# Head sums over 128 moving columns, the blank fill ahead of the weights, and re-planned call lists, in a kernel of convolutional attention, linear attention and a mixture of experts

## The edit

1. **Head sums.** The moving operand has 128 columns, of which 8 are set. A new tile HZ (128 x 8 x 248, f32) is zero except for 8 columns in the middle of each of its 8 parts; a slice that slides over it puts the 8 columns where tile t of image j belongs. All matmuls of an image add to one group of 128 columns in PSUM. POOL fills HZ behind the pad.
2. **Warming.** 22 matmuls of ONES with ONES (65 x 128, bf16) stand first on PE.
3. **Start loads.** WC and VEC are issued by ACT's queue. XT of image 0 has a semaphore of its own, for which only conv_add(0) waits.
4. **Fill and weights.** pad lies in the first columns of W13's tile. The fill is issued behind the image loads, and W13 and W2 behind a wait on SP for the whole fill.
5. **Order.** New call lists on PE, ACT, DVE and POOL.

The diff, without the call lists:

```diff
+        pad = W13[:, 0:CAP // P * ROW].rearrange("p (k d) -> p k d", d=ROW)
...
+        HZ = sb("HZ", [P, B, (2 * B * T - 1) * H])
...
-        pad = sb("pad", [P, CAP // P, ROW])
...
             sp.dma_start(X[:, 0, :], x_ch[:, 0, :]).then_inc(ld_x[0], 16)
-            sp.dma_start(WC[:, :], w_conv).then_inc(ld_conv, 16)
-            sp.dma_start(VEC[:, :], vecs).then_inc(ld_vec, 16)
             sp.dma_start(CF[:, :], cst_f).then_inc(ld_cst, 16)
-            sp.dma_start(XT[:, 0, :, :], x_tok[:, 0, :, :]).then_inc(ld_x[0], 16)
+            sp.dma_start(XT[:, 0, :, :], x_tok[:, 0, :, :]).then_inc(ld_xt0, 16)
...
-            sp.dma_start(W13[:, :], w13).then_inc(ld_w13, 16)
-            sp.dma_start(W2[:, :], w2).then_inc(ld_w13, 16)
...
+            sp.wait_ge(rows_blank, 16 * (E + 1))
+            sp.dma_start(W13[:, :], w13).then_inc(ld_w13, 16)
+            sp.dma_start(W2[:, :], w2).then_inc(ld_w13, 16)
...
+            pool.memset(HZ[:, :, :], 0.0).then_inc(heads_ready, 1)
+            pool.wait_ge(heads_ready, 1)
+            pool.wait_ge(ld_cst, 16)
+            pool.tensor_copy(HZ[:, :, (B * T - 1) * H:B * T * H],
+                             CF[:, C_COS:C_COS + B * H].rearrange("p (g h) -> p g h", g=B)).then_inc(heads_ready, 1)
...
+            act.dma_start(WC[:, :], w_conv).then_inc(ld_conv, 16)
+            act.dma_start(VEC[:, :], vecs).then_inc(ld_vec, 16)
...
+            def warm_up():
+
+                pe.wait_ge(dve, 1)
+                for _ in range(22):
+                    pe.matmul(ps_aT[:, 0:P], ONES[:, :], ONES[:, :], start=True, stop=True)
...
-                pe.wait_ge(ld_x[i], 32)
+                pe.wait_ge(ld_x[i], 32 if i else 16)
...
+                if i == 0:
+                    pe.wait_ge(heads_ready, 2)
                 for j in range(first, end):
-                    heads = CF[:, C_COS + (i - j) * H:C_COS + (i - j + 1) * H]
                     for t in range(T):
-                        last = pe.matmul(ps_sc[:, j, t * H:(t + 1) * H], qk[:, i % 2, j, t * P:(t + 1) * P], heads,
-                                         start=True, stop=True)
+                        at = (B * T - 1 - (j * T + t)) * H
+                        last = pe.matmul(ps_sc, qk[:, i % 2, j, t * P:(t + 1) * P], HZ[:, i - j, at:at + B * T * H],
+                                         start=(j == 0 and t == 0), stop=(j == i and t == T - 1), skip_group_check=True)
...
-            dv.memset(ONES[:, :], 1.0)
+            link(dv.memset(ONES[:, :], 1.0))
...
-                dv.wait_ge(ld_x[i], 32)
+                dv.wait_ge(ld_xt0, 16) if i == 0 else dv.wait_ge(ld_x[i], 32)
```

More of the change, by code:

```diff
@@ L283, in hybrid_block @@
         qk_done = sem("qk_done")
+        heads_ready = sem("heads_ready")
         sc_done = sem("sc_done")
@@ L857, in _ @@
-            down(9); turn_x(13); gate_up(12); down(10); turn_x(14); gate_up(13); t_turn(2); down(11)
-            for s in range(13, BLOCKS + 1):
+            conv_scores(1); conv_out(0); conv_proj_qk(2); conv_proj_v(2); conv_turn(1); conv_scores(2)
+            conv_proj_qk(3); lin_turn(0); conv_out(1); lin_proj_v(0); lin_proj_qk(0); conv_turn(2); conv_scores(3)
+            conv_proj_v(3); conv_proj_qk(4); lin_scores(0, 0); conv_out(2); lin_turn(1); conv_proj_qk(5)
+            conv_proj_v(4); lin_proj_v(1); lin_out_turn(0, 0); conv_turn(3); lin_proj_qk(1); lin_out(0); conv_out(3)
@@ new lines, in _ @@
+            lin_out(4); lin_scores(6, 0); lin_scores(6, 1); lin_turn(7); lin_out_turn(5, 0); lin_out_turn(5, 1)
+            lin_proj_qk(7); lin_out(5); route_turn(4); t_turn(0); lin_out_turn(6, 0); route_logits(4); lin_proj_v(7)
+            lin_out_turn(6, 1); lin_scores(7, 0); lin_out(6); turn_x(0); lin_scores(7, 1); route_rank(4)
+            route_turn(5); turn_x(1); gate_up(0); route_logits(5); turn_x(2); gate_up(1); turn_x(3); gate_up(2)
+            down(0); lin_out_turn(7, 0); lin_out_turn(7, 1); count(1); route_rank(5); route_turn(6); turn_x(4)
@@ L859, in _ @@
+            lin_out(7); route_logits(6); gate_up(3); down(1); turn_x(5); gate_up(4); down(2); turn_x(6)
+            route_rank(6); gate_up(5); t_turn(1); down(3); route_turn(7); turn_x(7); gate_up(6); down(4)
+            route_logits(7); turn_x(8); gate_up(7); down(5); route_rank(7); count(2); turn_x(9); gate_up(8); down(6)
+            turn_x(10); gate_up(9); down(7); turn_x(11); gate_up(10); down(8); t_turn(2)
+            for s in range(10, BLOCKS + 1):
                 block_step(s)
@@ L1258, in _ @@
-            weigh(12); hidden(14); weights(17); weigh(13); hidden(15)
+            conv_max(0); conv_inverse(0); conv_max(1); conv_add(0); lin_stats(0); conv_inverse(1); lin_moments(0)
+            lin_eps(0); lin_norm(0); conv_max(2); conv_inverse(2); conv_add(1); lin_stats(1); lin_moments(1)
+            lin_eps(1); lin_norm(1); lin_products(0, 0); conv_max(3); lin_sum(0); lin_floor(0); lin_inverse(0)
+            lin_weights(0); conv_add(2); lin_values(0, 0); conv_inverse(3); lin_stats(2); lin_moments(2); lin_eps(2)
@@ L1259, in _ @@
+            t_read(2); hidden(10); weigh(9); hidden(11); weigh(10); hidden(12); weigh(11); hidden(13); weigh(12)
+            hidden(14); weights(17); weigh(13); hidden(15)
             for s in range(15, BLOCKS + 1):
```

152 lines of the change are left out of this document (68 added, 84 removed).

## The computation

```python
# 1. convolutional attention, per image
q, k, v = wq @ xf + bq, wk @ xf + bk, wv @ xf
sim = softmax(q.T @ k / sqrt(64) + key_mask, axis=2)
x = x + gamma * (v @ sim.T)
# 2. layer norm, linear attention with 8 heads and cosine weights over the 8
#    images as a causal sequence, added to x
# 3. layer norm, router over 8 experts, the best 2 of each token,
#    w2[e] @ (silu(w1[e] @ x) * (w3[e] @ x)), weighted, added to x
```

## Where the time went without the edit

| | us |
|---|---|
| median of 3 runs | 211.65 |
| lowest, highest | 210.78, 212.57 |
| the profiled execution | 212.31 |
| its span on the core | 210.2 |
| busy: PE, DVE, POOL, ACT | 161.9, 117.7, 89.5, 75.7 |

### One profiled run, no edit

One profiled execution on the slowest core, in us unless ns is written; L12 is line 12 of the kernel. 1 busy time (PEld: TensorE's weight loads), 2 busy tenths in 40 slices (PEclk: granted clock), 3 DMA queues, 4 the chain that ended last, 5 costly groups with the idle time before them and its releaser, 6 DMA issues.

```text
span 210.2 us, 4168 instructions
## 1 busy us (share of the span) xinstructions
PE 161.9 (77%) x1161; PEld 148.7 (71%) x1161; DVE 117.7 (56%) x475; ACT 75.7 (36%) x227; POOL 89.5 (43%) x94
## 2 busy tenths in 40 slices
PE   0998999999499998899997885731999899992000
PEld 0677888989499887799996875731999888881000
DVE  0525566888559888655453853412465555553154
ACT  2256767563471530021451553304242333330000
POOL 4001111215862267502756543774476556657000
PEclk9999999999969998555589699996699999999555
DMA  5789999950110001113101024111443220110395
GB/s 127 213 257 382 427 420 411 422 224 13 40 54 0 0 28 41 38 30 87 38 26 54 22 69 102 41 50 37 101 112 107 71 73 21 35 47 0 111 278 210
DMA packets 15475, 25.33 MB, mean 121 GB/s; under 512 B 3083, under 2 KB 13008, under 8 KB 14174
## 3 DMA queue, kind: packets, MB, share of 16 engines
q1 hardware_dynamic: 13182, 20.84, 29.7%
q0 software_dynamic: 2272, 4.24, 6.2%
HBM read 10.67 MB, written 14.85 MB: 121 GB/s over the span
## 4 chain that ended last, share of the span: by engine, by line
PE 67%; another core or an unknown queue 8%; issue 5%; DMA 5%; ACT 5%; DVE 3%; SPq 2%; POOL 1%; POOLq 1%; ACTq 1%; DVEq 0%
PE ps L809 18%; PE ps L720 7%; PE ps L820 7%; PE ps L733 5%; PE ps L681 4%; PE ps L661 4%; PE ps L743 3%; DMA num<-rows_y 3%; PE ps L795 2%; PE ps L671 2%; PE ps L698 2%; PE ps L699 2%; PE ps L646 2%; PE ps L705 2%
## 5 line engine op out<-in xcount | busy, mean ns | idle before, releaser
L483 POOL DMA_INDIRECT rows_y<-yb,xb x39 | 39.5, 1012 | 23.7 <-DVE yb L1204 14.7
L809 PE MATMUL ps<-xbT,WB 128*128 128x128 f32 x312 | 46.5, 297 | 2.5 <-issue 2.4
L809 PEld LDWEIGHTS ps<-xbT,WB 128*128 128x128 f32 x312 | 42.4, 211 | 3.8 <-issue 3.8
L474 POOL DMA_INDIRECT rows_x<-xrow,slot x32 | 34.3, 1071 | 24.2 <-DVE slot L1085 16.2
L1204 DVE TENSOR_SCALAR yb<-ps,xb 128x128 f32<-128x128 f32 x39 | 13.6, 348 | 39.3 <-PE ps L820 23.5
L590 ACT ACTIVATE gate<-ps 128x256 f32<-128x256 f32 x39 | 14.9, 384 | 41.2 <-PE ps L809 28.7
L820 PE MATMUL ps<-W,hid 128*128 x156 | 25.0, 285 | 1.1 <-DVE hid L1183 1.1
L795 PE MATMUL ps<-CF,xb 128*128 128x128 f32 x39 | 11.8, 303 | 14.4 <-ACT xbT L584 11.2
L820 PEld LDWEIGHTS ps<-W,hid 128*128 128x128 f32 x156 | 21.4, 199 | 1.7 <-issue 1.5
L720 PEld LDWEIGHTS ps<-CF,qk 128*128 128x128 f32 x144 | 20.4, 223 | 0.2
L720 PE MATMUL ps<-CF,qk 128*128 128x8 f32 x144 | 20.4, 275 | 0.0
(11 more groups left out here) (128 smaller groups left out, 286.9 us busy)
## 6 DMA issues: line engine op xcount, KB each, us to landing
rows_x<-pad SPq DMA_DIRECT2D x8, 1105.0 KB, 21.5
xb<-rows_x SPq DMA_DIRECT2D x39, 65.0 KB, 1.9
W<-in_w SPq DMA_DIRECT2D x1, 2048.0 KB, 10.3
num<-rows_y SPq DMA_DIRECT2D x8, 192.0 KB, 4.6
X<-in_x_ch SPq DMA_DIRECT2D x8, 128.0 KB, 3.2
XT<-in_x_tok SPq DMA_DIRECT2D x8, 128.0 KB, 3.6
W<-in_w SPq DMA_DIRECT2D x1, 1024.0 KB, 12.2
out_tok<-num SPq DMA_DIRECT2D x4, 192.0 KB, 3.6
```

The lines of the kernel that those rows point to most:

```text
L474: pool.indirect_dma_start(rows_x, bass.IndirectOffsetOnAxis(ap=slot[:, g:g + 1], axis=0), xrow[:, g // TOP_K, g % TOP_K, :], None, bounds_ ...
L483: pool.indirect_dma_start(rows_y, bass.IndirectOffsetOnAxis(ap=xb[:, n, DEST_COL:ROW].bitcast(I32), axis=0), yb[:, n, :], None, bounds_che ...
L809: last = pe.matmul(ps_gu[s % 3][:, k * P:(k + 1) * P], WB[:, s % WBS, k * P:(k + 1) * P], xbT[:, s % XBT, :], start=True, stop=True)
```

## A guess before measuring

PE was taken to bound the 82.4 to 106.3 stretch only through its half clock, with a lull bounded by something else. 212.3 - 3.0 (start) - 7.0 (clock) - 2.0 (order) = 200.3, 199.6 as median; forecast 200 us, range 190 to 209.

## Timing with the edit

New time over old: 0.959, so faster.

The changed kernel took 202.47 us in the median (201.54 to 203.84), beside 211.22 for the kernel before: a ratio of 0.959, 95% interval 0.950 to 0.967. It ran in two more sets, each beside its own runs of before: 199.34 beside 210.10 (ratio 0.956, 0.942 to 0.970) and 204.87 beside 212.76 (0.968, 0.960 to 0.977). The ratios leave disturbed runs out, so they are not exactly those of the medians; by medians they are 0.959, 0.949 and 0.963. The forecast was 200, range 190 to 209.

What follows compares the result with a forecast made beforehand.

Steps and rivals of the forecast that it cites:

- The clock, -7: From 82.4 to 106.3 PE runs at half clock; wider head sums keep it full, gaining 7 us, bounds 6 to 11.4.
- busy time alone doesn't hold the clock: Inside the long hole PE was busy 10.50 of 10.50 us, yet the clock stayed at 0.50.
- The rival that columns of zeros would not help: The clock still falls because the gate doesn't take zero columns for work; 206 to 209 us, chance 0.14.
- 1.00 where the head sums of images 6 and 7 run: Sign of the clock term: granted clock 1.00 at these head sums, 16 of them in about 1.9 us.
- That DVE comes next: With the clock full from 82.4 on, DVE's 14.82 us of work bound the stretch; at 84% busy it takes 17.6 us.
- The width's own price, 0: Head sums with 128 moving columns instead of 8 cost nothing extra; upper bound +3.2 us for 144 instructions.
- The start, -3.0: Sooner first projection and sooner full clock through image 1's scores gain 3.0 us; bounds -0.9 to -3.8, or +0.8.
- the gain is handed on: PE work behind the scores of image 1 has hardly a gap, so the start's gain passes on.
- The new order, -2: Third table, for blocks 17 to 38, is turned and cast sooner in the new call lists; 2 us, bounds 0 to -9.
- At nothing: POOL's filling of HZ and the moved fill and weights cost or gain nothing, being covered before first use.
- That the lull goes too: Rival: the new mix of scatters and stores dissolves half the 17 us of unknown-queue waits; 187 to 195 us, chance 0.18.
- That it grows past 31: Slower rival: the chain's 17 us of remote waits grow to 31 as blocks overlap indirect DMAs; over 213.8 us, chance 0.08.

Runs made afterwards that it cites:

- wide_old: The kernel before with only the head sums widened to 128 moving columns from HZ, old order and old start; 204.71 us beside 212.94.
- start_old: The changed kernel with WC and VEC back on SP's queue and the first projections waiting for XT0; 205.46 us beside the changed kernel's 204.87.
- no_warm: The changed kernel without the 22 warming matmuls; 204.76 us beside 212.94 for the kernel before, 0.962 by medians.
- narrow_new: The changed kernel with its head sums back at 8 moving columns, each a group of its own; 209.27 us beside 212.94 for the kernel before.
- fill_old: The changed kernel with W13 and W2 loaded ahead of the blank fill, as before; 205.16 us beside the changed kernel's 204.87.

## Afterwards

### Why the prediction was right, and where it was not

*The clock, -7.* Right, and the main term. The stretch between the head sums of image 6 and the first gate_up got 6.0 us shorter in the profiled execution (some 2 more for the same work), 7.0 in wide_old, and the time of wide_old fell by 8.2. The argument that busy time alone doesn't hold the clock held: wide_old, with the old lists of work and its head sums widened from 8 to 128 columns, most of them zeros, kept 1.00 from 79.15 to 95.46. The rival that columns of zeros would not help is out. The sign "1.00 where the head sums of images 6 and 7 run" came for image 7 and in part for image 6: in the three profiles of the changed kernel a dent of 3.4 us falls into the latter (74.78 to 78.20 in the first), in start_old and no_warm it doesn't. What makes it is not shown; so the width keeps the clock up for most of the stretch, not in every part of it. The Trainium skill (TensorE: Matmul & The Clock Gate, Part 1: The HAM clock gate) has the clock follow how busy TensorE is; narrow_new, busy 28.33 of 30.72 us at 0.50, does not agree. The transposes, the largest item of the earlier trace rows, ran at full clock here:

```profile
L751 PE MATMUL ps<-CF,num 128*128 128x128 f32 x72 | 9.9, 275 | 0.5 <-ACT xnT L552 0.5
```

72 of them took 275 ns on the mean. That DVE comes next, as the sum had it, fits wide_old: there it is busy for 87% of the stretch (14.24 of 16.31 us), level with PE, where the sum took 84%.

*The width's own price, 0.* Nearly right. At full clock 16 head sums take:

```profile
89.53 1.95 PE L738 MATMUL ps<-HZ,qk 128*128 128x128 f32 x16
```

against 1.85, 0.1 more, so 0.9 us for 144. The upper bound, by mean durations, was 3.2.

*The start, -3.0.* 2.6 us in the profiled execution at the scores of image 1, since the clock was at full by 8.04; 1.2 in the profile of the third set, where it was not (13.79). The first projection starts at 3.92 (3.7 forecast) since WC lands then: its load from ACT's queue takes 3.2 us and not the 2.5 that X0's row lent it. The warming takes 2.53 us, 0.115 each (0.116 forecast), and is hidden. That it brings the clock sooner is not borne out: image 1 ran at the low clock in seven of the ten profiles above. In the runs' times the sooner loads are worth 0.6 us, less than they can tell. The step "the gain is handed on" is not borne out: between start_old and the changed kernel it was gone at the first gate_up.

*The new order, -2.* This failed, and the term should have been 0. The table came 20 us sooner, more than forecast, and the blocks gained -0.1. The wait for "remote" was seen, and put into a rival as something that the order might dissolve; it was the bound of that stretch, and its end kept its distance of some 11.2 us from the last scatter, wherever the table was cast. The prediction had said that most of the 13.5 us isn't the order's; by the blocks' time none of it was.

*At nothing.* Right. POOL fills HZ from 2.63 to 4.68, its first use for image 0 is at 15.09, and the weights are first used at 87.5, as forecast far behind the fill. The move of the fill itself is worth nothing by time (fill_old, 0.3), though without it the first scatter comes 2.8 us later.

*The rivals.* That the lull goes too named the right place, POOL's indirect DMAs, and the wrong cure: the new mix of scatters and stores leaves 15 us of unknown queue on the chain (8% of 199.4; 16 and 18 in the other two profiles), where it was 17. That it grows past 31 did not happen.

In sum: -7 was -6.0 to -8.2; -3 and -2 were together 0 to -2.6 in the time, as the whole change less wide_old shows (7.9 to 10.8 less 8.2), or -3.7 by narrow_new. The forecast of 200 for 199 to 205 came out since the one large term was right.

### What to carry to other kernels

When TensorE is busy all the time and its granted clock is at the lower level, look at what its instructions move, not at how busy it is: matmuls of few moving columns that each load new weights could here be widened with zeros for some 5% of their time (1.85 to 1.95 us for 16), and a clock that stays full was worth far more. Ahead of re-planning a stretch, find what its last wait is for: an order that makes a table 20 us sooner gives nothing while the blocks ahead of its readers wait for something else. And a gain at the start is worth only what is left of it where the next bound begins, so ask there.

### What the runs showed of the hardware that was not expected

Readers of TensorE's results started up to 6.5 us after the matmuls' modelled ends (128.25 to 134.74) while GpSimd issued indirect DMAs 1.28 us apart; with the stores moved off GpSimd the waits for "remote" in that place went, and the kernel ran in 184.0 us and not 204.9. How the one delays the other is not shown; a memset of about 0.45 us between them shortened the wait there to 3.5 us, so it seems to hang on indirect DMAs in an unbroken run and not on GpSimd being busy. The clock's first rise varied between executions of the same kernel: image 1's projection took 0.65 us in two of the three profiles of the changed kernel and 1.06 in the third, with nothing changed.
